# Splitting the negated score maxima before their transposition instead of after it

**Profile.** One profiled execution on the slowest core, in us unless ns is written; L12 is line 12 of the kernel. 1 busy time (PEld: TensorE's weight loads), 2 busy tenths in 40 slices (PEclk: granted clock), 3 DMA queues, 4 the chain that ended last, 5 costly groups with the idle time before them and its releaser, 6 DMA issues.

```text
span 6993.1 us, 119693 instructions
## 1 busy us (share of the span) xinstructions
PE 6472.8 (93%) x35616; PEld 3555.5 (51%) x35616; DVE 4884.8 (70%) x9803; ACT 3678.2 (53%) x4903; POOL 1219.2 (17%) x1826
## 2 busy tenths in 40 slices
PE   6899999999999999999999999999999999999998
PEld 5355373553736536364363644636446374553734
DVE  4867668576685766857678586785867758677585
ACT  3453735537455474544646446464464645647455
POOL 1013021130211203012030120302203022130212
PEclk9899999999999999999999999999999999999999
DMA  1302011020110201102011020110301103011020
GB/s 46 50 8 43 17 31 30 8 46 18 31 26 8 46 18 31 26 8 51 13 31 26 8 51 13 31 26 8 56 8 31 26 8 56 8 31 29 16 44 7
DMA packets 144384, 187.36 MB, mean 27 GB/s; under 512 B 32736, under 2 KB 76768, under 8 KB 143712
## 3 DMA queue, kind: packets, MB, share of 16 engines
q1 hardware_dynamic: 143712, 179.00, 13.8%
HBM read 124.38 MB, written 50.33 MB: 25 GB/s over the span
## 4 chain that ended last, share of the span: by engine, by line
PE 55%; issue 21%; DVE 12%; POOL 7%; ACT 2%; DVEq 1%; SPq 1%; DMA 0%; POOLq 0%; ACTq 0%
PE banks L1179 15%; PE bank L1393 10%; PE bank L1361 9%; DVE neg L1090 5%; PE banks L1381 5%; PE banks L1425 4%; PE bank L1179 3%; PE bank L1292 3%; DVE neg L1082 2%; POOL r L739 2%; PE banks L1190 2%; PE bank L1290 1%; ACT r L859 1%; POOL ln_s L722 1%; PE bank L1190 1%
## 5 line engine op out<-in xcount | busy, mean ns | idle before, releaser
L859 ACT ACTIVATE r<-banks 128x1024 f32<-128x1024 f32 x2048 | 2002.4, 1024 | 560.4 <-PE banks L1381 558.6
L1090 DVE TENSOR_REDUCE neg<-bank 128x1 f32<-128x512 f32 x2560 | 1646.7, 685 | 471.6 <-PE bank L1361 468.1
L1393 PE MATMUL bank<-r,v_aug 128*32 128x512 f32 x8192 | 1108.3, 615 | 10.1 <-ACT r L859 10.1
L1082 DVE TENSOR_REDUCE neg<-bank 128x1 f32<-128x1024 f32 x768 | 919.4, 1219 | 147.9 <-PE bank L1361 141.0
L720 POOL TENSOR_TENSOR ln_s<-ln_s,cols 128x1 f32<-128x1 f32 x512 | 131.1, 256 | 3821.5 <-DVE ln_s L956 3821.5
L1425 PE MATMUL banks<-w_f,r 128*128 128x256 f32 x2048 | 566.3, 403 | 24.2 <-DVE r L1137 16.0
L1412 PE MATMUL banks<-r_a,w_f 128*128 128x512 f32 x1024 | 539.4, 636 | 33.7 <-DVE r L1137 33.3
L1425 PEld LDWEIGHTS banks<-w_f,r 128*128 128x128 f32 x2048 | 351.4, 189 | 180.1 <-issue 99.8
L739 POOL TENSOR_TENSOR r<-r 128x512 f32<-128x512 f32 x256 | 326.1, 1274 | 517.7 <-DVE r L1128 517.1
L714 POOL TENSOR_TENSOR r<-r 128x256 f32<-128x256 f32 x256 | 198.0, 773 | 1131.3 <-DVE r L1027 1131.3
L814 ACT ACTIVATE r<-banks 128x512 f32<-128x512 f32 x128 | 76.1, 595 | 502.3 <-PE banks L1190 502.3
(11 more groups left out here) (171 smaller groups left out, 11502.9 us busy)
## 6 DMA issues: line engine op xcount, KB each, us to landing
q_scratch<-q_parts SPq DMA_DIRECT2D x64, 512.0 KB, 4.3
q_first<-q_scratch SPq DMA_DIRECT2D x192, 128.0 KB, 4.5
q_second<-q_scratch SPq DMA_DIRECT2D x192, 128.0 KB, 6.1
q_own<-q_scratch SPq DMA_DIRECT2D x192, 128.0 KB, 7.8
q_late<-q_scratch SPq DMA_DIRECT2D x192, 128.0 KB, 6.3
xs<-x SPq DMA_DIRECT2D x64, 256.0 KB, 2.8
out<-xf SPq DMA_DIRECT2D x32, 512.0 KB, 3.0
w_f<-W SPq DMA_DIRECT2D x2, 1024.0 KB, 9.2
```

Of the source, the lines that this page charges most:

```text
L859: a(probs[:, 4 * (c % 2) + h, :], ps03[:, lo:lo + 2, :].rearrange("p a n -> p (a n)"), ACT.Exp, scale=1.0 / HD ** 0.5).then_inc(S["p"], 1)
L1082: last = v.tensor_reduce(neg[:, u % 2, n:n + 1], ps47[:, lo:lo + 2, :].rearrange("p a n -> p (a n)"), AX.X, ALU.max, negate=True).then_inc ...
L1090: v.tensor_reduce(neg2[:, n, r:r + 1], src, AX.X, ALU.max, negate=True).then_inc(S["mx"], 1)
L1393: last = mm(bank[7][32 * h:32 * h + 32, :], v_aug[:, TT * r + c, u % KV, :], probs[:, 4 * (c % 2) + h, r * HALF:(r + 1) * HALF], start=(c ...
```

**Old kernel.**

| what | value |
|---|---|
| median of three executions | 6996.9 us |
| profiled execution, its own time | 6994.8 us |
| span of the profile | 6993.1 us |
| TensorE matmul busy | 6472.8 us (93%), 35616 instructions |
| VectorE busy | 4884.8 us (70%), 9803 instructions |
| ScalarE busy | 3678.2 us (53%), 4903 instructions |
| granted TensorE clock, mean | 0.983 |
| exponentials, ScalarE, line 859 | 2048 x 1024 ns |
| narrow reductions, VectorE, line 1090 | 2560 x 685 ns |
| wide reductions, VectorE, line 1082 | 768 x 1219 ns |
| high part, ScalarE, line 854, 16 x 128 | 128 x 257 ns |

**Reference program.**

```python
scores = jnp.einsum('bghnd,bhsd->bghns', q, k)        # 4 groups x 4 kv heads
attn = jax.nn.softmax(scores / SCALE, axis=-1)
out = jnp.einsum('bghns,bhsd->bghnd', attn, v)
```

**Patch.** The 128 x 16 negated maxima are split before the transposition. VectorE copies them to fp32r (high) and subtracts the copy from the original (low), each 128 x 16, with a semaphore between. TensorE transposes both as one 128 x 32 tile. ScalarE copies the 32 x 128 result to SBUF in one instruction; this copy gives the bank back and releases the DMAs. VectorE's step "ml" on 16 x 128 is gone. In wide units the two VectorE steps stand where a bare semaphore increment stood.

```diff
@@ given_back
             if k == "mt":
-                return "m_parts", key[1] + 1
+                return "m_rows", key[1] + 1
@@ SyncE
-                        sp.wait_ge(S["m_parts"], at(b, "m_parts", u + 1))
+                        sp.wait_ge(S["m_rows"], at(b, "m_rows", u + 1))
...
-                                             m_parts[:, i, :].bitcast(F32)).then_inc(S[f"m{u % SLOTS}"], 16)
+                                             m_rows[GR * TT * i:GR * TT * (i + 1), :].bitcast(F32)).then_inc(S[f"m{u % SLOTS}"], 16)
@@ ScalarE
-                        a(m_parts[:, 0, :], src[0:GR * TT, 0:P], ACT.Copy).then_inc(S["mt1"], 1)
+                        a(m_rows[:], src[0:2 * GR * TT, 0:P], ACT.Copy).then_inc(S["m_rows"], 1)
@@ VectorE
+            def split_maxima(b, u):
+
+                high, low = n_parts[:, u % 2, 0, :], n_parts[:, u % 2, 1, :]
+                if u >= 2:
+                    dve.wait_ge(S["m_rows"], at(b, "m_rows", u - 1))
+                v.tensor_copy(high, neg[:, u % 2, :]).then_inc(S["neg_step"], 1)
+                dve.wait_ge(S["neg_step"], at(b, "neg_step", u + 1 if u < WIDE else 2 * u - WIDE + 2))
+                v.tensor_tensor(low, neg[:, u % 2, :], high.bitcast(F32), ALU.subtract).then_inc(S["nm"], 1)
...
                             if n == GR * TT - 1:
                                 dve.wait_ge(S["mx"], at(b, "mx", maxima_done(u + 1, 0)))
-                                dve.sem_inc(S["nm"], 1)
+                                split_maxima(b, u)
...
                         if n == GR * TT - 1:
                             dve.wait_ge(S["mx"], at(b, "mx", maxima_done(u + 1, 0)))
-                            v.tensor_tensor(neg[:, u % 2, :], neg2[:, :, 0], neg2[:, :, 1], ALU.min).then_inc(S["nm"], 1)
-                    elif k == "ml":
-                        u = key[1]
-                        (src,) = full(dve, b, ("mt", u))
-                        dve.wait_ge(S["mt1"], at(b, "mt1", u + 1))
-                        v.tensor_tensor(m_parts[:, 1, :], src[0:GR * TT, 0:P], m_parts[:, 0, :].bitcast(F32), ALU.subtract).then_inc(S["m_parts"], 1)
+                            v.tensor_tensor(neg[:, u % 2, :], neg2[:, :, 0], neg2[:, :, 1], ALU.min).then_inc(S["neg_step"], 1)
+                            dve.wait_ge(S["neg_step"], at(b, "neg_step", 2 * u - WIDE + 1))
+                            split_maxima(b, u)
@@ TensorE
-                        flip(key, [neg[:, u % 2, :]])
+                        flip(key, [n_parts[:, u % 2].rearrange("p i n -> p (i n)").bitcast(F32)])
```

More of the change, by code:

```diff
@@ L346, in program @@
             "x2": 4, "k_high": KV, "keys": 2 * KV, "part1": 4, "parts": 4, "v1": 2, "bo": 2,
-            "q_out": 64, "mx": (2 * NU - WIDE) * GR * TT, "nm": NU, "mt1": NU, "m_parts": NU,
+            "q_out": 64, "mx": (2 * NU - WIDE) * GR * TT, "nm": NU, "neg_step": 2 * NU - WIDE, "m_rows": NU,
             "p": NU * TT * GR, "o_copy": NU, "recip": NU, "div": NU,
@@ L461, in program @@
         neg = sb("neg", [P, 2, GR * TT])
-        m_parts = sb("m_parts", [GR * TT, 2, P], F32R)
+        n_parts = sb("n_parts", [P, 2, 2, GR * TT], F32R)
+        m_rows = sb("m_rows", [2 * GR * TT, P], F32R)
         recip = sb("recip", [P, TT, GR])
```

**Predicted.** No engine is full in layer 1's attention; TensorE's stops for VectorE and ScalarE form the chain. -53.8 + 15 + 13 = -26 us, perhaps with a little of VectorE's freed time, gives 6969 us, range 6940 to 7002.

**Outcome.** Change in run time: +0.64%.

The changed kernel takes 7039.94 us (median of 5, 7028.76 to 7042.23) against 6988.78 us of the kernel before (5 runs beside it): ratio 1.0064, 95% interval 1.0051 to 1.0077. By the ratio it is slower by about 45 us (by the two medians 51), where 6969 us were forecast.

A forecast was written before the change was run, and what follows sets the result against it.

The forecast's parts named there:

- the gain: Layer 1's attention: TensorE's waits for VectorE's later subtraction, 53.8 us in all, go nearly completely.
- the length of the added steps: Two dependent 128x16 VectorE steps ahead of each transposition: 175 ns each, some 30 ns idle, 0.4 us a unit.
- the transpositions and wide unit 1: 0.4 us in full behind last wide and last narrow unit, 13 us; wide units 0 and 1 hide it.
- units 4 and 5: Four narrow units a turn: 0.17 us slack behind the minimum leaves about 0.23 us each, 15 us over 16 turns.
- narrow units 3 to 6: All four narrow units of a turn pay the same, about 0.23 us each, 15 us over 16 turns.
- The side bound: 54 us become other waits; 0.4 us in eight units, 51 us, perhaps a third gained: about 7030 us; chance slower 0.14.

**Why the prediction was wrong.**

**The main cause.** The change gained what was forecast and lost it, and more, mostly to TensorE's clock. Layer 1's attention has eight units in each of the loop's 16 turns. At two places in each turn, behind units 3 and 6, VectorE divides an attention output right after a unit's last maxima, and TensorE waits for that division to give back a bank. The new copy and subtraction stand ahead of the division, so TensorE's stop grew from 0.98 to 1.49 us, and behind 27 of 32 such stops the granted clock fell from 1.00 to 0.50. With one unused matmul put into the stop, and every VectorE step as late as in the changed kernel, the time went from 7039.94 to 6989.39 us: about 50 us are the clock's. With the split put behind the division it was 6972.41 us: another 17 us are the stop's own length. With the two steps added to the kernel before at these places alone it went from 6994.73 to 7042.51 us.

The Trainium skill, "TensorE: Matmul & The Clock Gate", section "A second HAM failure mode: psum-queue depth-cycling", tells of another kernel, in which TensorE idles briefly between groups of matmuls often enough that its clock swings between the two levels. The trace agrees: the stop ahead of these falls is 1.50 us, between groups of matmuls, and not a long silence.

**Right in size, partly by luck: the gain.** The prediction took the whole 53.8 us that TensorE had waited for VectorE's old subtraction as gain. The kernel with ScalarE's one copy and without the new steps took 6936.92 us, 57.8 us less than the kernel before beside it (6994.73 us). But between the profiled executions TensorE's idle time fell by only 41.1 us, as its waits for the exponentials and for the wide maxima grew by 17 us; the other 22.3 us are matmul busy time, from a mean clock of 0.986 in place of 0.983, which the prediction did not have. The idle time thus fell by about three quarters of the old wait.

**Right: the length of the added steps.** Two steps of 175 ns with some idle, 0.4 us for a unit, were forecast. The trace has 175 ns each, and a unit pays 0.46 to 0.52 us where nothing hides them (the stretches from one transposition to the next, without the steps against with them).

**Right: the transpositions and wide unit 1.** At the transpositions of unit 2 and unit 7, where TensorE already stood waiting for the maxima, the prediction counted the 0.4 us in full, 13 us in all, and nothing for the wide units 0 and 1. TensorE's wait for the maxima at these two places rose by 15.3 us (14.4 to 29.7 us), and the stretch from unit 0's transposition to unit 1's stayed the same (32.11 us in the kernel without steps, 32.10 us with the split behind the division). For unit 0 it is less clean: the long stretch from unit 7's transposition to the next unit 0's was 8.8 us longer in all over 15 turns with the split behind the division than without the steps. The clock fell in 8 of these 15 stretches against 3 of 15; where it did not fall, the stretch was about 0.2 us longer (230.4 against 230.2 us).

**Too small: units 4 and 5.** Of the 0.4 us for the two steps the prediction took off 0.17 us, VectorE's idle time behind the minimum, and kept 0.23 us for a narrow unit. That idle time was no slack: from the kernel without steps to the one with the split behind the division, the stretch from unit 3's transposition to unit 4's grew from 27.33 to 27.81 us, and the next, to unit 5's, from 25.48 to 26.00 us. In that kernel all steps together cost 35.5 us (6972.41 against 6936.92), against 28 us in the prediction, and a part of the 35.5 us is the clock's, as the stretch to unit 0 shows. That would still have been a gain.

**Wrong, and the step that failed:** the prediction treated narrow units 3 to 6 alike, at 0.23 us each. It looked at which TensorE waits end on the maxima, and not at what VectorE does next after the point where the steps are inserted. Behind units 3 and 6 that is a division with TensorE already waiting for it, about 0.98 us each time. The wait was in the trace of before (59.4 us, 76 times), the division stands right behind the minimum in the timeline, and neither went into the sum. In these units the place ahead of the division cost 67.5 us (7039.94 against 6972.41), where the sum had 7 us (32 of the 64 narrow units at 0.23 us).

**Missed: the clock.** The sum added waits only and had no term for the clock. The mean granted clock was 0.983 before and 0.976 after, which is about 238 and 338 us at half speed; with the stop filled it was 0.986, and 50.6 us came back. The Trainium skill, on the page "TensorE: Matmul & The Clock Gate", section "Terms", puts the penalty of throttled time at that time multiplied by one minus the rate; an estimate by it for the 100 us more at half speed is 50 us. The trace comes near: TensorE's busy time rose by 45.7 us, at the same 35616 matmuls.

**The side bound.** The forecast's strongest way to a slower time, 0.4 us paid in all eight units with a third of the gain kept, gave about 7030 us, near the result but by a mechanism that the runs rule out: without the steps the gain was 57.8 us, far more than a third, and with the split behind the division at two places the kernel was still 22 us faster than before.

**What to carry to other kernels.**

A step added to an engine's list is paid by whoever waits for the step behind it. Before inserting one, read in the timeline what that engine does next and who is already stopped for it; moving the same two instructions behind that step was worth 67.5 us here. When a change lengthens a stop of TensorE, read the granted clock in the windows behind it, and if the stop can't be shortened, filling most of it with an unused matmul is a cheap trial (50.6 us here). Compare the mean granted clock of the two traces first: 0.983 against 0.976 told where to look.

**What the runs showed of the hardware.**

At the same 32 places, a stop of about 0.98 us was followed by a fall of the clock in none, in three kernels (before, with the split behind the division, without the steps); a stop of 1.40 us was followed by one in 17 (the two steps added to the kernel before), and a stop of 1.50 us in 27 (the changed kernel). The same stop of 1.50 us, with the same work ahead of it, had the clock fall in one turn and not in another. Most falls here cost about 1.55 us up to the next transposition, so 0.4 us of VectorE work at such a place cost about 2 us, the longer stop and the fall together. Not all time at half speed costs alike: the kernel with the filled stop has 2 x 0.014 x 6986.4 = 196 us of it, 142 us less than the changed kernel, and gained 50.6 us by that, not 71. Between the two profiled executions its matmuls' busy time, without the added ones, fell by 64.5 us (6518.5 to 6454.0 us), and 10.4 us of that came back as time in which they waited. What decides in which turns the clock falls was not tried and stays open.
